# Dense experts in 64 by 64 tiles of TensorE, with the down product's row halves in banks of their own

## The diff under test

The up product of each image is issued as two matmuls of 64 output columns in place of one of 128. The down product is split by rows: the hidden rows 0 to 63 accumulate in bank 0 of `yp`, rows 64 to 127 in bank 1, where before one bank held the whole product and the two banks alternated by expert. VectorE adds the bias to the first half, adds the second half, and multiplies by the weight, in three operations in place of one. The next expert's downs wait until both halves are read. TensorE's loop over the units of the first dense stretch is unrolled.

```diff
-                        for a in range(2):
-                            rows_of = slice(C * a, C * a + C)
-                            mm = pe.matmul(hp[:, s % 2, a, 0:TW], w1[rows_of, s * P:(s + 1) * P], S[rows_of, b, :],
-                                           start=True, stop=True)
+                        for j in range(2):
+                            for a in range(2):
+                                rows_of, half = slice(C * a, C * a + C), slice(C * j, C * j + C)
+                                at = s * P + C * j
+                                mm = pe.matmul(hp[half, s % 2, a, 0:TW], w1[rows_of, at:at + C], S[rows_of, b, :],
+                                               start=True, stop=True)
...
-                                wait(pe, weighted, E * (2 * u + b) + e - 1)
+                                wait(pe, joined, E * (2 * u + b) + e)
                             for a in range(2):
-                                mm = pe.matmul(yp[C * a:C * a + C, e % 2, 0:TW], w2[:, e, c, :], hs[:, s % (2 * CH0), a, :],
-                                               start=(c == 0), stop=(c == CH0 - 1))
+                                for r in range(2):
+                                    half = slice(C * r, C * r + C)
+                                    mm = pe.matmul(yp[C * a:C * a + C, r, 0:TW], w2[half, e, c, :],
+                                                   hs[half, s % (2 * CH0), a, :],
+                                                   start=(c == 0), stop=(c == CH0 - 1))
...
-                    for u in units(pe, D1 - 1):
+                    for u in range(D1 - 1):
...
-                            dve.scalar_tensor_tensor(out=pr[:, e % 2], in0=yp[:, e % 2, 0:TW], scalar=b2[:, e:e + 1],
-                                                     in1=WB[:, b, e, :], op0=ALU.add, op1=ALU.mult).then_inc(weighted, 1)
+                            wait(dve, weighted, E * n + e)
+                            dve.tensor_scalar(both[:], yp[:, 0, 0:TW], b2[:, e:e + 1], None, ALU.add).then_inc(halved, 1)
+                            dve.wait_ge(halved, E * n + e + 1)
+                            dve.tensor_tensor(both[:], yp[:, 1, 0:TW], both[:], ALU.add).then_inc(joined, 1)
+                            dve.wait_ge(joined, E * n + e + 1)
+                            wait(dve, summed, E * n + e - 1)
+                            dve.tensor_tensor(pr[:, e % 2], both[:], WB[:, b, e, :], ALU.mult).then_inc(weighted, 1)
```

More of the change, by code:

```diff
@@ L986, in build @@
             pr = sbuf(ctx, "weighted", [P, 2, TW])
+            both = sbuf(ctx, "joined_halves", [P, TW])
             wpb = sbuf(ctx, "block_weights", [P, 4, PWC])
@@ L996, in build @@
             yp = psum(ctx, "y_psum", [P, 2, 512])
-            up_done, gelu_done, down_done, weighted, summed = (
-                sem(ctx, "p4_" + s) for s in ("up", "gelu", "down", "weighted", "summed"))
+            up_done, gelu_done, down_done, weighted, summed, joined, halved = (
+                sem(ctx, "p4_" + s) for s in ("up", "gelu", "down", "weighted", "summed", "joined", "halved"))
             pid_in, turned, turned_in = (sem(ctx, "p4s_" + s) for s in ("pid", "turned", "turned_added"))
```

## The program it belongs to

```python
w_dense = jnp.sum(jax.nn.one_hot(top_i, E, dtype=xf.dtype) * top_w[..., None], axis=1)
out = jnp.zeros_like(xf)
for e in range(E):
    h = jax.nn.gelu(xf @ W1[e] + b1[e], approximate=False)      # 64 -> 256
    out = out + w_dense[:, e:e + 1] * (h @ W2[e] + b2[e])        # 256 -> 64
```

## Baseline

| | |
|---|---|
| median of 3 runs | 2356.47 us (2356.41 to 2357.71) |
| profiled execution, its time | 2349.94 us |
| profiled execution, its span | 2348.1 us |
| TensorE matmul busy | 2075.9 us, 88% |
| VectorE busy | 1431.8 us, 61% |
| ScalarE busy | 1329.1 us, 57% |
| GpSimd busy | 941.5 us, 40% |

### One profiled run, no edit

How to read it: one execution, slowest core, us unless ns; L and a number is a source line. 1 busy time by engine, 2 the same in 40 slices (tenths; PEclk the granted TensorE clock), 3 DMA queues, 4 the chain that set the end, 5 groups by cost and what they waited for, 6 DMA issues and landing times. The chain is left out here.

```text
span 2348.1 us, 38747 instructions
## 1 busy us (share of the span) xinstructions
PE 2075.9 (88%) x11032; PEld 1041.5 (44%) x11032; DVE 1431.8 (61%) x3127; ACT 1329.1 (57%) x2442; POOL 941.5 (40%) x989
## 2 busy tenths in 40 slices
PE   8965777676999999999999899999699999469996
PEld 4432344343333334555555333333488887223332
DVE  7962488984444445666666344444487788428888
ACT  6740344324555556777777455555466666257885
POOL 3430000035777771111111677775366666111122
PEclk9986899877999999999999999999799999679998
DMA  7755434425455556555554244442010111023431
GB/s 229 230 137 140 107 95 102 100 68 150 111 121 129 134 115 150 142 138 140 139 140 133 60 95 95 95 95 53 14 40 36 39 39 36 33 64 116 117 108 68
DMA packets 171232, 243.64 MB, mean 104 GB/s; under 512 B 55891, under 2 KB 142004, under 8 KB 167924
## 3 DMA queue, kind: packets, MB, share of 16 engines
q1 hardware_dynamic: 140804, 196.87, 32.9%
q0 software_dynamic: 22912, 32.61, 5.8%
q10 hardware_dynamic: 7408, 12.85, 1.8%
HBM read 157.98 MB, written 77.82 MB: 100 GB/s over the span
## 5 line engine op out<-in xcount | busy, mean ns | idle before, releaser
L1280 ACT ACTIVATE hidden<-hidden_psum,b 128x896 f32<-128x896 f32 x384 | 366.2, 1004 | 306.1 <-PE hidden_psum L1150 304.7
L1338 DVE SCALAR_TENSOR_TENSOR weighted<-y_psum,b,w_bc 128x448 f32<-128x448 f32 x192 | 131.2, 683 | 389.2 <-PE y_psum L1165 375.9
L1150 PE MATMUL hidden_psum<-tokens,w 64*128 64x448 f32 x1536 | 345.6, 569 | 14.8 <-DMA b<-in_b 11.5
L1165 PE MATMUL y_psum<-hidden,w 128*64 128x448 f32 x1536 | 332.2, 554 | 1.6 <-DVE weighted L1338 1.6
L209 ACT ACTIVATE ln_r<-ln_var,eps 128x448 f32<-128x448 f32 x224 | 142.3, 635 | 313.1 <-PE ln_var L198 185.9
L518 POOL DMA_INDIRECT scr_sorted<-moved_rows,position x256 | 259.0, 1012 | 77.7 <-issue 73.1
L1069 POOL DMA_INDIRECT moved_rows<-scr_sorted_out,position x256 | 250.0, 977 | 79.9 <-issue 77.8
L1293 ACT ACTIVATE hidden<-hidden_psum,block_weights 128x256 f32<-128x256 f32 x560 | 220.1, 475 | 91.3 <-PE hidden_psum L1214 91.3
L169 PE MATMUL ln_xc<-X,centre 128*128 128x448 f32 (+1 forms) x448 | 223.3, 582 | 19.0 <-DVE xn L230 7.5
L1150 PEld LDWEIGHTS hidden_psum<-tokens,w 64*128 64x128 f32 x1536 | 133.6, 188 | 197.2 <-ACT hidden L1280 100.6
L220 DVE SCALAR_TENSOR_TENSOR ln_q<-ln_var,ln_rr 128x448 f32<-128x448 f32 x224 | 139.1, 621 | 126.2 <-ACT ln_rr L215 124.9
(11 more groups left out here) (199 smaller groups left out, 3254.9 us busy)
## 6 DMA issues: line engine op xcount, KB each, us to landing
w_bc<-scr_wtok SPq DMA_DIRECT2D x48, 896.0 KB
block_weights<-in_pair_w SPq DMA_DIRECT2D x140, 258.5 KB, 2.8
scr_xn<-xn SPq DMA_DIRECT2D x80, 224.0 KB, 1.9
tokens_plus_y<-scr_xn SPq DMA_DIRECT2D x56, 224.0 KB, 2.6
out<-out_tile SPq DMA_DIRECT2D x56, 224.0 KB, 2.4
X<-in_x ACTq DMA_DIRECT2D x13, 896.0 KB, 6.0
scr_sorted<-zero SPq DMA_DIRECT2D x56, 165.0 KB, 4.3
block_rows<-scr_sorted SPq DMA_DIRECT2D x140, 66.0 KB, 2.5
```

What stands on the lines that cost most here:

```text
L1150: mm = pe.matmul(hp[:, s % 2, a, 0:TW], w1[rows_of, s * P:(s + 1) * P], S[rows_of, b, :], start=True, stop=True)
L1165: mm = pe.matmul(yp[C * a:C * a + C, e % 2, 0:TW], w2[:, e, c, :], hs[:, s % (2 * CH0), a, :], start=(c == 0), stop=(c == CH0 - 1))
L1280: act.activation(hs[:, k % (2 * CH0)], hp[:, k % 2, :, 0:TW], ACT.Gelu, bias=b1[:, e, c:c + 1])\
```

## On the chip

Run time stayed within half a per cent, down by 0.27%.

Timed side by side, the changed kernel took 2346.45 us (median of 18 runs, 2338.66 to 2352.36) against 2351.79 us before (18 runs): a ratio of 0.9973, 95% interval 0.9962 to 0.9983. That is 5.3 us faster, about a quarter of the 20 us that was forecast; the median of before here is that of more runs than the 2356.47 above. The two profiled executions took 2349.94 us before and 2349.84 after. They hide the gain, because the after one reached the dense stage 3.1 us later (558.1 against 555.0), through code that the change leaves alone; over the profiles of all kernels here this start varied from 553.8 to 560.0. So stages are compared by their own lengths.

What follows compares the result with a forecast made beforehand. The prediction took TensorE to bound both dense stretches. Gains of 5 us in the first and 15 in the second sum to 20 us, giving 2336 us, 8 in 10 between 2325 and 2358.

Steps and rivals of the forecast that it cites:

- That alternating shapes cost about 0.34 us per expert, and that four tiles run abreast, so that equal shapes give 3.02: In both dense stretches, up and down both in 64 by 64 tiles cut an expert from 3.36 to 3.02 us.
- That the round through the banks takes 3.24 us at the most, and that the sum may use 0.16 us gained per expert: Down group, two PSUM reads and handing over: at most 3.24 us a round; 0.16 us gained for each of 96 experts per stretch.
- a hope of 3.15: For the round through the single pair of banks: perhaps 3.15 us, below the stated most of 3.24.
- That the first stretch gives 5 us: Dense work ahead of the block stage: of 15 us only about 5 count, as scattered rows must land first.
- That the scatter's end is a fixed mark: End of the first dense stretch: last scatter taken to start at 878.45, dense work ending at 889.22, limiting the gain.
- That the second stretch gives 15 us, under a cap of 17 set by the gathers: Dense work behind the block stage: 15 us gained, fitting under the 17 us left after the last gather lands.
- The rival, tiles that overlap only in pairs: In dense matmuls, 32 records take 16 steps, 6.0 us per expert, kernel about 2860 us; held unlikely, slower at 0.15.
- Its milder form: In dense matmuls, a fifth more time per record, kernel about 2470 us; no chance of its own, slower at 0.15.

## Afterwards

### Why the prediction was right or wrong

The main cause of the measured 5.3 us is that the change swaps one limit for another just under it. TensorE's two products in one tile shape cost 3.01 us per expert in place of 3.36, but the down product now has a single pair of PSUM banks, and the round through them (down group, VectorE's two reads, release of the next down group) takes 3.28. Of the 0.35 us that the equal shape sets free, 0.08 arrive. Releasing the banks after one VectorE operation, with the second row half left out of the output, brought the period (the time from one expert to the next) to 3.01, with one or with four operations on VectorE; releasing them one operation later than the change does brought it to 3.95 and the kernel to 2450.7 us.

- **That alternating shapes cost about 0.34 us per expert, and that four tiles run abreast, so that equal shapes give 3.02:** right. The measured floor is 3.01 us. With only the up product in 64 by 64 and the down product left in 128 by 64, up and down took 1.66 us each, 3.32 in all. The Trainium skill, "TensorEngine Tiling (Array Packing)", section "Key Properties", says that changing the tiling mode, and not only the tile, drains the TensorE; the trace agrees, with about 0.15 us per change (1.66 against 1.50).
- **That the round through the banks takes 3.24 us at the most, and that the sum may use 0.16 us gained per expert:** this step failed. The terms were of the right kind, but the round measured 3.28 us, beyond the stated bound: 1.79 for the down group and its end (1.78 in the prediction), 0.69 + 0.62 for the two reads (at most 1.36), and 0.18 for handing over (0.1). And the sum did not even use the bound but 3.20, a value between it and a hope of 3.15. 0.08 too much in a gain of 0.16 is half of it, 96 x 0.08 = 7.7 us in each stretch. The Trainium skill, "TensorEngine Tiling (Array Packing)", section "PSUM Bottleneck", says that tiling speeds up the TensorE but not the emptying of PSUM; the trace agrees: two reads of 0.69 and 0.62 us stand in the round where one of 0.68, on the other bank, stood beside it before.
- **That the first stretch gives 5 us:** this step failed too, it gave none (+0.9 us in one pair of profiles). The costs of a single pair of banks at the stretch's start and end stood at nothing in it. It was sized by GpSimd's last scatter, as if TensorE's side were free to win. But TensorE's side hardly got shorter: the 7.4 us that the shorter time per expert brings over 92 experts were taken back by 5.0 us at the start, where one pair of banks instead of two lets TensorE stand 7.38 us for the first routing weights (1.58 before), and 3.0 us at the end, where the last two experts stand a round apart and three operations follow. Moving VectorE's wait for the weights behind the join shortened the stand to 5.68 us but won only 0.4 us there, and the kernel took the same time (2345.41 us).
- **That the scatter's end is a fixed mark:** wrong. GpSimd's scatters took 390.2 us before and 395.5 after the change, and 410.6 and 411.5 us in the two kernels with a period of 3.01. With that period and one VectorE operation GpSimd stood 14.1 us for the fetches of the rows that it scatters; with the weight loads of a tile cut from 1792 to 1008 KB it stood for none, the scatters took 392.7 us, and the kernel 2330.24 us in place of 2354.36. So in that kernel the traffic of the weight loads is what held the fetches up. The delay does not simply grow as the period gets shorter: the scatters took 386.8 us at a period of 3.32 and 394.3 at 3.95. So even a perfect round would not have brought the forecast gain in a dependable way: the kernels with a period of 3.01 and full weight loads took 2354.36 and 2365.80 us.
- **That the second stretch gives 15 us, under a cap of 17 set by the gathers:** right in kind, too large in size. It gave 6.7 us. The last gather started at 1635.52 and its rows were turned back at 1646.03, so the gathers did not cap it; the period did. The cap itself was sound: with a period of 3.01 the last turn came 3.07 us after the last gather had started, and the stretch was 15.9 us shorter than before.
- **The rival, tiles that overlap only in pairs:** did not come about; sixteen records took the time of eight. Its milder form was summed wrongly: a fifth more per record makes 3.62 us per expert, 0.26 more than before the change, and so about 2407 us and not 2470.

What stays open: in the kernel in which VectorE reads only one row half, ten runs spread from 2334.07 to 2359.11 us, and the profile is of one at 2358.46, so how late the scatters come seems to differ from run to run, and no profile of a fast one exists. The block stage of after was 2.2 us longer than before in one profile each; between kernels that leave it alone its length varied from 408.6 to 417.0 us, so nothing is concluded from it. Which part of the DMA path holds the row fetches up isn't shown, nor why the scatters themselves ran longer, 277.6 us in sum, with four VectorE operations and a period of 3.01 (266.4 with one operation). TensorE's unrolled loop was not tried by itself. It acts in the first stretch alone, while the gain measured here is in the second.

### What to carry to other kernels

When a change splits an accumulation over more PSUM banks, write down the round (the matmul group, its end, every read up to the release, the hand-over) before counting what the matmuls save: here TensorE could go from 3.36 to 3.01 us, and the round let it reach 3.28. Count the ends too: losing the second buffer costs once at each start and end of a pipeline, 8.0 us here. And don't take the end of a side stream on shared DMA engines for a fixed mark: it moved by up to 21 us when the main loop, with its refills, ran faster.

### What the runs showed of the hardware

- Four 64 by 64 fp32 tiles of TensorE ran fully abreast: sixteen records of 448 columns each in 1.50 us, where eight records of 128 by 64 tiles take 1.51.
- An up group in 64 by 64 tiles took 1.66 us against 1.70 in tiles of 64 by 128, although both kernels changed shape around it. The kernel with this edit (and TensorE's loop unrolled) was 7.2 us faster than before the change (2345.07 against 2352.24).
- After a stand of 7.38 us a down group took 3.06 us in place of 1.73; after one of 5.68 us two groups took 3.27 and 2.96. The granted clock was 0.56 and 0.62 of full speed there. Behind 34 us without matmuls (granted clock 0.53) it was 0.63 from 916 to 930, in the block stage, and 1.00 from 930 to 1000.
- GpSimd's 256 scatters took 411.5 us while the hardware queue, weight loads above all, moved 23.00 MB in 265 us, and 392.7 us while it moved 14.17 MB. GpSimd's waits for row fetches went from 14.1 us to none.
